# Queries from a transposed x, centred by one matmul a group, with the norm moved into the softmax scale

### Which function is being tuned?

```python
def layernorm(x):                       # over the last axis, eps 1e-5
    return (x - mean(x)) / sqrt(var(x) + eps)
# x, ctx (32, 128, 128), mask (32, 128, 128); all float32
q = layernorm(x)
scores = where(mask, -1e9, q @ ctx^T / sqrt(128))
att = softmax(scores) @ ctx                      # per batch
x = x + tanh(g_xattn) * (att^T @ W_merge^T + b_merge)
h = layernorm(x)                                 # 4096 tokens
expert = argmax(softmax(h @ Wr))                 # 8 experts, one a token
out = x + tanh(g_ffn) * p_max * (gelu(h @ W1[expert] + b1[expert]) @ W2[expert] + b2[expert])
```

### What does the change do?

x is also loaded transposed (a ninth array, `x_t`, features on the partitions, 2 MB more to read). One f32 matmul a group with a constant matrix (identity minus 1/128) subtracts the mean over the features from four batches of it, so that nothing is normalised ahead of the scores and nothing is transposed. The inverse deviation r1 of each token, which is a row of the scores, enters as the scale of the softmax's Exp, and the bias is the negated row maximum times r1 (`shift_scores`, VectorE). r1 of groups 1 and up comes from GpSimd, that of group 0 from ScalarE. The order of the loads, of the constants and of the steps on each engine is changed to go with it; the merge weights stay on VectorE in all rounds.

```diff
-                dst, src, done = {"mask": (mk, mask, mk_in), "ct": (ct, ctx_t, ct_in), "cn": (cn, ctx_n, cn_in)}[what]
+                dst, src, done = {"mask": (mk, mask, mk_in), "qt": (xt_in, x_t, qt_in), "ct": (ct, ctx_t, ct_in), "cn": (cn, ctx_n, cn_in)}[what]
                 sp.dma_start(dst[:, bs, :], src[:, bs, :]).then_inc(done[i], 16)
             def load_x(i):
                 bs = slice(XLOADS[i][0] * G, XLOADS[i][1] * G)
                 sp.dma_start(xs[:, bs, :], x[:, bs, :]).then_inc(x_in[i], 16)
+            load_in("qt", 0)
+            load_in("ct", 0)
             load_x(0)
+            sp.dma_start(wm_wr_sb[:, :], wm_wr).then_inc(small_in, 16)
+            load_in("qt", 1)
             load_x(1)
-            load_in("ct", 0)
-            sp.dma_start(wm_wr_sb[:, :], wm_wr).then_inc(small_in, 16)
+            for what, i in [("cn", 0), ("ct", 1), ("qt", 2)]:
+                load_in(what, i)
             load_x(2)
-            load_in("cn", 0)
-            load_in("ct", 1)
+            for what, i in [("cn", 1), ("mask", 2), ("ct", 2), ("cn", 2), ("qt", 3)]:
+                load_in(what, i)
             load_x(3)
-            for what, i in [("cn", 1), ("mask", 2), ("ct", 2), ("cn", 2)]:
-                load_in(what, i)
+            load_in("mask", 3)
+            load_in("ct", 3)
             load_x(4)
-            for what, i in [("mask", 3), ("ct", 3), ("cn", 3)]:
-                load_in(what, i)
+            load_in("cn", 3)
...
-            nc.gpsimd.memset(ident[:, :], 0.0)
+            nc.gpsimd.memset(ones_b[:, :], 1.0).then_inc(ones_up, 1)
+            nc.gpsimd.memset(center[:, :], -1.0 / D)
             nc.gpsimd.memset(ident_b[:, :], 0.0)
             nc.gpsimd.memset(eps[:, :], EPS)
             nc.gpsimd.memset(epsd[:, :], EPS * D)
-            nc.gpsimd.memset(ones_b[:, :], 1.0)
+            nc.gpsimd.memset(ident[:, :], 0.0)
...
-            for m in (ident, ident_b):
-                nc.gpsimd.affine_select(out=m[:, :], in_=m[:, :], compare_op=ALU.not_equal, fill=1.0,
-                                        base=0, pattern=[[-1, P]], channel_multiplier=1)
+            for m, fill in ((center, 1.0 - 1.0 / D), (ident_b, 1.0), (ident, 1.0)):
+                nc.gpsimd.affine_select(out=m[:, :], in_=m[:, :], compare_op=ALU.not_equal, fill=fill,
+                                        base=0, pattern=[[-1, P]], channel_multiplier=1).then_inc(ident_up, 1)
...
-                pool.wait_ge(var1, g - 1)
+                pool.wait_ge(var1, g)
...
             merge_bias()
+            rstd_q(1)
             rstd_q(2)
-            rstd_q(3)
             mask_bias(2)
             mask_bias(3)
             first_indirect()
+            rstd_q(3)
             mask_bias(4)
             mask_bias(5)
             rstd_q(4)
-            mask_bias(6)
-            mask_bias(7)
-            rstd_q(5)
             for g in range(NG):
                 scatter(g)
+                if g < 3:
+                    rstd_q(5 + g)
                 if g < 2:
-                    rstd_q(6 + g)
+                    mask_bias(6 + g)
...
-            def norm_q(g, js=range(G)):
-                sc.wait_ge(shift1, g + 1)
-                if g >= 2:
-                    sc.wait_ge(q_turned, g - 1)
-                for j in js:
-                    b = G * g + j
-                    nc.scalar.activation(qn[:, g % 2, D * j:D * j + D], xs[:, b, :], ACT.Identity,
-                                         bias=nmr1[:, b:b + 1], scale=r1[:, b:b + 1]).then_inc(normed1, 1)
-
             def q_copy(g):
-                sc.wait_ge(q_turned, g + 1)
+                sc.wait_ge(q_centered, g + 1)
                 if g >= 2:
                     sc.wait_ge(scored, g - 1)
                 nc.scalar.copy(qt[:, g % 2, :], q_ps[:, :]).then_inc(q_up, 1)
             def softmax_exp(g):
-                sc.wait_ge(max_up, g + 1)
+                sc.wait_ge(shift_up, g + 1)
                 if g >= 2:
                     sc.wait_ge(mixed, g - 1)
                 for j in range(G):
                     js = slice(S * j, S * j + S)
                     last = nc.scalar.activation(prob[:, g % 2, js], s_ps[g % 2][:, js], ACT.Exp,
-                                                bias=nmax[:, g % 2, j:j + 1],
+                                                bias=shift[:, g % 2, j:j + 1], scale=r1[:, G * g + j:G * g + j + 1],
                                                 accum_out=rsum[:, g % 2, j:j + 1])
...
+            def rstd_first():
+
+                sc.wait_ge(aggr1, 1)
+                nc.scalar.activation(ve1[:, 0:G], ag1[:, 0:G, 1], ACT.Ln, bias=epsd[:, 0:1],
                                      scale=float(D)).then_inc(log1, 1)
-                sc.wait_ge(log1, g + 1)
-                nc.scalar.activation(r1[:, bs], ve1[:, bs], ACT.Exp, scale=-0.5).then_inc(rstd0, 1)
+                sc.wait_ge(log1, 1)
+                nc.scalar.activation(r1[:, 0:G], ve1[:, 0:G], ACT.Exp, scale=-0.5).then_inc(rstd0, 1)
             nc.scalar.preload_act_table_set("natural_log_exp_and_others")
             nc.scalar.dma_start(mk[:, 0:G, :], mask[:, 0:G, :]).then_inc(mk_in[0], 16)
             nc.scalar.dma_start(gates_b_sb[:, :], gates_b.partition_broadcast(P)).then_inc(gates_in, 16)
             nc.scalar.dma_start(mk[:, G:2 * G, :], mask[:, G:2 * G, :]).then_inc(mk_in[1], 16)
-            sc.wait_ge(ident_up, 1)
-            rstd_first(0)
-            norm_q(0, range(0, G // 2))
             q_copy(0)
+            sc.wait_ge(ident_up, 3)
+            rstd_first()
             sc.wait_ge(gates_in, 16)
             nc.scalar.activation(exp_2g[:, :], gates, ACT.Exp, scale=2.0).then_inc(exp_2g_up, 1)
-            rstd_first(1)
-            norm_q(1, range(0, G // 2))
+            q_copy(1)
             softmax_exp(0)
-            q_copy(1)
             mix_copy(0)
-            norm_q(2, range(0, G // 2))
             softmax_exp(1)
-            norm_q(2, range(G // 2, G))
             q_copy(2)
             for i in range(2, NG + 2):
-                if i == 2:
-                    x1_copy(0)
-                    mix_copy(1)
-                if i + 1 < NG:
-                    norm_q(i + 1, range(0, G // 2))
-                if 2 < i:
-                    x1_copy(i - 2)
-                if i + 1 < NG:
-                    norm_q(i + 1, range(G // 2, G))
+                x1_copy(i - 2)
                 rstd_h(i - 2)
-                if 2 < i < NG + 1:
+                if i < NG + 1:
                     mix_copy(i - 1)
                 if i < NG:
                     softmax_exp(i)
...
-            def shift_q(g):
-
-                bs = slice(G * g, G * g + G)
-                if g < 2:
-                    dve.wait_ge(rstd0, g + 1)
-                else:
-                    dve.wait_ge(rstd1, g - 1)
-                nc.vector.scalar_tensor_tensor(nmr1[:, bs], ag1[:, bs, 0], -1.0, r1[:, bs], ALU.mult,
-                                               ALU.mult).then_inc(shift1, 1)
-
-            def norm_half(g):
-
-                for j in range(G // 2, G):
-                    b = G * g + j
-                    nc.vector.tensor_scalar(qn[:, g % 2, D * j:D * j + D], xs[:, b, :], ag1[:, b, 0:1], r1[:, b:b + 1],
-                                            ALU.subtract, ALU.mult).then_inc(normed0, 1)
-
             def row_max(g):
                 dve.wait_ge(scored, g + 1)
                 if g >= 2:
                     dve.wait_ge(exp_up, g - 1)
                 nc.vector.tensor_reduce(nmax[:, g % 2, :], s_ps[g % 2][:, :].rearrange("p (b k) -> p b k", b=G), AX, ALU.max,
                                         negate=True).then_inc(max_up, 1)
+
+            def shift_scores(g):
+
+                if g == 0:
+                    dve.wait_ge(rstd0, 1)
+                else:
+                    dve.wait_ge(rstd1, g)
+                dve.wait_ge(max_up, g + 1)
+                nc.vector.tensor_tensor(shift[:, g % 2, :], nmax[:, g % 2, :], r1[:, G * g:G * g + G],
+                                        ALU.mult).then_inc(shift_up, 1)
...
             stats_q(0)
             aggregate_q(0)
-            shift_q(0)
-            norm_half(0)
-            stats_q(1)
-            aggregate_q(1)
-            shift_q(1)
+            row_max(0)
+            shift_scores(0)
             dve.wait_ge(exp_2g_up, 1)
             then(nc.vector.tensor_scalar(exp_2g1[:, :], exp_2g[:, :], 1.0, None, ALU.add))
             then(nc.vector.reciprocal(inv_2g1[:, :], exp_2g1[:, :]))
             nc.vector.tensor_scalar(tg[:, :], inv_2g1[:, :], -2.0, 1.0, ALU.mult, ALU.add).then_inc(gates_up, 1)
-            row_max(0)
-            norm_half(1)
             dve.wait_ge(gates_up, 1)
             dve.wait_ge(small_in, 16)
             nc.vector.tensor_scalar(wmg[:, :], wmt, tg[:, 0:1], None, ALU.mult)
-            stats_q(2)
+            stats_q(1)
             invert_sums(0)
             merge_weights(0)
+            aggregate_q(1)
+            stats_q(2)
```

(91 more changed lines are left out.)

### What did one profiled run look like?

One profiled execution on the slowest core, in us unless ns is written; L12 is line 12 of the kernel. 1 busy time (PEld: TensorE's weight loads), 2 busy tenths in 40 slices (PEclk: granted clock), 3 DMA queues, 4 the chain that ended last, 5 costly groups with the idle time before them and its releaser, 6 DMA issues. The chain is left out here.

```text
span 149.4 us, 4109 instructions
## 1 busy us (share of the span) xinstructions
PE 129.0 (86%) x1080; PEld 118.7 (79%) x1085; DVE 119.1 (80%) x549; ACT 110.1 (74%) x381; POOL 92.2 (62%) x126
## 2 busy tenths in 40 slices
PE   0998799979879889515999999999999999999991
PEld 0365587878869877414999999999999999999980
DVE  0579878999998889969998999888788788788620
ACT  3364877989789574344688888888888888888760
POOL 7348883388787777776822785555555555555563
PEclk9999999999999999955799999999999999999998
DMA  4899999997111111115431332222222222200010
GB/s 120 187 411 402 421 440 431 424 371 170 58 41 37 58 56 55 60 55 124 114 80 54 77 92 87 74 57 76 68 62 68 68 72 65 73 35 18 35 32 0
DMA packets 12150, 19.54 MB, mean 131 GB/s; under 512 B 2241, under 2 KB 8900, under 8 KB 11616
## 3 DMA queue, kind: packets, MB, share of 16 engines
q1 hardware_dynamic: 9392, 14.72, 29.4%
q0 software_dynamic: 2304, 4.37, 8.6%
q10 hardware_dynamic: 432, 0.20, 0.7%
HBM read 14.36 MB, written 5.37 MB: 132 GB/s over the span
## 5 line engine op out<-in xcount | busy, mean ns | idle before, releaser
L475 POOL DMA_INDIRECT out<-ob,oidx x39 | 39.5, 1013 | 33.4 <-DVE ob L913 31.6
L616 ACT ACTIVATE act<-bank,w1s 128x128 f32<-128x128 f32 x156 | 44.5, 369 | 10.5 <-PE bank L1200 10.3
L1200 PE MATMUL bank<-htt,w1s 128*128 128x128 f32 x312 | 42.7, 281 | 0.0
L1213 PE MATMUL bank<-w2s,act 128*128 128x128 f32 x312 | 41.3, 275 | 0.3 <-ACT act L616 0.3
L1200 PEld LDWEIGHTS bank<-htt,w1s 128*128 128x128 f32 x312 | 39.3, 198 | 0.3 <-ACT htt L607 0.3
L433 POOL DMA_INDIRECT table<-rows,slot x32 | 32.4, 1012 | 11.0 <-issue 10.2
L1213 PEld LDWEIGHTS bank<-w2s,act 128*128 128x128 f32 x312 | 38.0, 192 | 0.5 <-ACT act L616 0.5
L895 DVE COPY w1s<-w 128x516 f32 x39 | 18.1, 465 | 9.6 <-ACT act L616 8.3
L600 ACT ACTIVATE hln<-hx 128x128 f32<-128x128 f32 x39 | 19.7, 507 | 1.7 <-DMA hx<-table 1.7
L899 DVE COPY w2s<-w 128x512 f32 x39 | 19.1, 489 | 0.0
L913 DVE SCALAR_TENSOR_TENSOR ob<-bank,gp,xz 128x128 f32<-128x128 f32 x39 | 13.2, 339 | 4.2 <-PE bank L1213 4.2
(11 more groups left out here) (142 smaller groups left out, 203.2 us busy)
## 6 DMA issues: line engine op xcount, KB each, us to landing
hx<-table SPq DMA_DIRECT2D x39, 67.0 KB, 2.1
w<-in_w SPq DMA_DIRECT2D x1, 2064.0 KB, 18.4
w<-in_w SPq DMA_DIRECT2D x1, 2048.0 KB, 22.6
xs<-in_x SPq DMA_DIRECT2D x3, 512.0 KB, 7.3
ct<-in_ctx_t SPq DMA_DIRECT2D x1, 1024.0 KB, 11.3
cn<-in_ctx_n SPq DMA_DIRECT2D x1, 1024.0 KB, 13.8
out<-ob,oidx POOLq DMA_INDIRECT x39, 2.3
table<-zrow SPq DMA_DIRECT2D x1, 536.0 KB, 27.3
```

Source lines behind the costliest of these rows:

```text
L475: nc.gpsimd.indirect_dma_start(out=out, out_offset=bass.IndirectOffsetOnAxis(ap=oidx[u][:, 0:1].bitcast(U32), axis=0), in_=ob[u][:, :], in ...
L616: last = nc.scalar.activation(act[u][:, cs], up_ps[u][:, cs], ACT.Gelu, bias=w1s[u][:, F + c:F + c + 1])
L1200: last = nc.tensor.matmul(up_ps[u][:, cs], w1s[u][:, cs], htt[u][:, :], start=True, stop=True)
L1213: last = nc.tensor.matmul(dn_ps[u][:, 0:D], act[u][:, cs], w2s[s % STEP][:, cs], start=(c == 0), stop=(c == FC - 1))
```

### What were the times without the change?

| | |
|---|---|
| time, median of 3 runs | 150.8 us (150.69 to 151.58) |
| profiled execution, its own time | 151.26 us |
| span of its instructions | 149.4 us |
| busy: TensorE / VectorE / ScalarE / GpSimd | 129.0 / 119.1 / 110.1 / 92.2 us |
| attention rounds, about 12 to 62 us: VectorE busy in 32 to 38 us | 5.60 of 6.00 us |
| ScalarE and TensorE busy in the same stretch | 5.31 and 5.05 us |
| last value of the first tile table written (VectorE) | 63.9 us |
| first tile load issued, first tile normalised from | 66.2 us, 68.6 us |
| TensorE's granted clock: to 62 us, 66 to 70 us, 70 us to the end | 1.00, 0.50, 0.97 |

### What happened to the run time?

New time over old: 1.0145, so slower.

In the first measurement the changed kernel took 153.45 us (median of 4 runs, 152.78 to 153.80), the kernel before 151.19 us (4 runs, 150.69 to 151.66): a ratio of 1.0145, interval 1.0088 to 1.0202, so slower by 2.2 us. Measured again in more runs it took 151.92 us (11 runs, 150.84 to 152.95) beside 151.60 us (20 runs), a ratio of 1.0008, interval 0.9971 to 1.0046, which is no measurable difference. All medians, run counts and ratios in this document are those of the undisturbed, fast runs (each measurement's slower ones, none to five, are left out), and a ratio need not be exactly the quotient of two medians.

A forecast was written before the change was run, and what follows sets the result against it. It took VectorE, idle only 0.2 us of a 6.3 us middle round, to bound the attention rounds. Start +0.8, rounds +0.3 and late wait -0.5 us summed to +0.6 us: 151.4 us, range 149.7 to 153.4.

The forecast's parts named there:

- +0.6 us forecast: Whole kernel: 0.8 us lost at the start plus 0.3 in the rounds, minus 0.5 given back late.
- The start gets worse: Start: x of group 0 loads third, delaying statistics, gates and bias copies; first residual slips up to 1.8 us, +0.8 stays.
- The centring and early scores save nothing: Start: centring and early scores gain 0 us, since the statistics are what come last.
- the next round has slack for half of the slip: Round after the first residual: absorbs half of the slip of up to 1.8 us, leaving +0.8 us.
- The wait for GpSimd's inverse deviation: Start: group 1's new rstd stands behind GpSimd's 3.6 us bias chain, delaying group 1's shift and the bias copies.
- ScalarE's time comes off a side track: Attention rounds: removing about 1.8 us of norms per round shortens nothing; the mix copy stands behind x1's statistics.
- 0 to 0.1 us a round: Attention rounds: net cost of the shift's wait and the f32 matmul, up to 0.5 us over five rounds.
- the way to a slower kernel: Softmax: Exp with scale takes 487 instead of 366 ns, up to 3 us in six rounds, giving 154 us.
- One f32 matmul of 0.9 us instead of 0.63 us of transposes: TensorE, each round: four transposes (0.63 us) become one 128x512 f32 matmul, estimated at 0.9 us.
- The late wait of 1.1 us gives back 0.5 us: Late round: VectorE waits 1.1 us for TensorE; the change should give back about 0.5 us.
- The untouched tiles: Expert tiles, 70 to 149 us: unchanged, so only the moment the rounds hand over can move the end.

### Why was the prediction right and where it was wrong?

The forecast was 151.4 us with a range of 149.7 to 153.4: a slightly slower kernel. The first measurement, a ratio of 1.0145, means 153.0 us from the 150.8 of before; eleven further runs, at a ratio of 1.0008, mean 150.9 us. Both lie in the range, though the four first runs themselves had a median of 153.45 us, just above it. The +0.6 us forecast stand between +2.2 us, which the repeat did not confirm, and a difference that more runs cannot tell from none. Most of the steps in between fell, and their errors cancelled: that the number fits is luck.

**The main cause, outright.** Two effects have to be kept apart, the change itself and the moment at which TensorE's clock came back. The change itself costs little, 0.3 us by the medians and 0.7 us by the traces, because a gain at the start and a loss in the later rounds nearly cancel. With TensorE kept busy by 24 plain matmuls in the gap between rounds and tiles, so that its granted clock stayed at 1.00 there, the kernel before took 150.69 us and the changed one 151.03 us (spans 148.6 and 149.3 us). In that pair the changed kernel is 1.21 us ahead at the second residual (the residual is x plus the merged attention, once a round) (1.92 us in the first pair of profiles) and takes 1.90 us more from there to the eighth (2.44 us in the first pair). Exp's scale per partition is the largest part of this loss: with the scale alone taken out (such a kernel leaves out the inverse deviation) it took 149.43 instead of 151.03 us, and 1.04 of the 1.90 us were gone. The other 0.86 us were not taken apart. Of the 0.5 us more in the first pair, 0.4 us lie in one round, in which a shift of VectorE (the product of row maximum and inverse deviation) took 0.61 instead of 0.16 us beside a mask multiplication of GpSimd.

The rest of the first measured 2.2 us is not a price of the change that a repeat bears out. In the first pair of profiles 1.3 of the 1.4 us between the spans arose between the fourth and the sixth tile, where TensorE's clock came back from 1.2 to 2.4 GHz at 73.1 us before and at 75.9 us after. When the same changed kernel was profiled again the clock came back at 74.6 us, the span was 0.7 us shorter, and over 11 runs the kernel was not measurably slower. For the other three of the first four runs this is not shown. They have no trace, their spans were 151.2 to 152.0 us beside the 150.8 us of the profiled one, and two of the three had a mean granted clock (0.971 and 0.972) above that run's 0.966. Why all four lay high stays open.

The steps of the forecast, in short, and what came of each:

**The start gets worse: x of group 0 is the third load and lands at 8.8 us, the first residual slips by up to 1.8 us, 0.8 us of it stay.** Wrong, in the arrival of x and so in sign. The third load of the old order was there at 8.82 us, and the forecast gave the new third load, x, the same time; it was there at 6.78 us, and at 6.16 to 6.63 us in the other five traces of the changed kernel and its variants. The early loads moved faster (313 instead of 187 GB/s in the second fortieth of the span), which was not taken apart. The gates were ready at 9.4 us instead of 9.9, because VectorE no longer has the statistics and the shift of group 1 ahead of them, so GpSimd's bias chain also began earlier, and the new shift of group 1 ran at 14.43 us and not at 17. The wait for GpSimd's inverse deviation that was forecast is there, but it is 0.23 us. The first residual came 0.70 us earlier (0.26 us in the second trace, 0.02 us in the pair with filler), never later.

**The centring and early scores save nothing, and the next round has slack for half of the slip.** Wrong, and this is the change's one clear gain. From the first to the second residual the kernel before took 7.31 us and the changed one 6.09 to 6.13 us. In the trace before, the merge matmuls started at 23.36 us, behind transposes that waited for ScalarE's norms, and the row maximum of group 2 at 21.95 us; in the changed kernel they started at 21.49 and 20.14 us. Whether the missing norms or the new order of TensorE's steps did it was not separated.

**ScalarE's time comes off a side track.** Right for the middle rounds, not for the round just named. ScalarE does 8.5 us less work (101.6 instead of 110.1 us busy), and no round behind the second residual became shorter than before.

**0 to 0.1 us a round, because VectorE bounds it.** Wrong: the round from the fourth to the fifth residual went from 6.30 us to 7.01 and, in the second trace of the changed kernel, 6.61 us, the next from 6.12 to 6.62 and 6.61 us. VectorE was nearly full before, but the pace is now set by a ring through both engines: row maximum, shift, four Exps, inverse sums, merge weights, VectorE's list, next row maximum. The forecast saw the shift's 0.1 to 0.2 us in it, but priced Exp as before. It named an Exp as slow as Identity (487 ns) as the way to a slower kernel, at 3 us: the mechanism was right, the size was 456 ns against 366. That is 1.34 us from the first residual to the eighth in each of the two pairs of traces with and without the scale; at the tile table they differ by 1.66 and 1.89 us, but x also arrived 0.35 us earlier in both traces without it. The Trainium skill has this price: "ScalarE: Activation LUTs", section "What ACT_TABLE_LOAD costs", says that each [128,1] pointer operand adds about 93 ns to an ACTIVATE. The traces agree with 90 ns (456 against 366, and 367 again with the scale out).

**One f32 matmul of 0.9 us instead of 0.63 us of transposes.** Undersized (the 0.9 us had no row behind it), and off the path of the middle rounds. It took 1.10 us in a middle round; when it was made a bf16 matmul of 0.38 us, a middle round from row maximum to row maximum still took 6.61 us. Only the way from the first to the second residual became shorter, by 0.30 us.

**The late wait of 1.1 us gives back 0.5 us.** It did not come back: VectorE's waits in that round fell from 1.08 to 0.32 us, but the round took 6.62 us instead of 6.12, since the ring above holds there too.

**The untouched tiles.** The forecast said that only the hand-over can move the end. That put the clock at nothing without a reason: the tiles' first microseconds run at half clock until it returns, and in four traces the return did not follow the hand-over. It was at 73.1, 75.9, 74.6 and 74.1 us where the tile tables were written at 63.71, 64.21, 64.17 and 62.51 us. Without the filler, 1.66 us gained at the table by leaving out the scale became 0.90 us by the spans of the two traces and 0.7 us by the medians.

### What carries over to other kernels?

Moving a normalisation into the scale of an Exp that must run anyway frees whole instructions, but where that Exp is in the ring that sets the pace and the norms were not, it makes the ring longer: 90 ns in each Exp cost 1.3 us from the first residual to the eighth, and 12.2 us of norms gave nothing in the middle rounds. What the change gained came from one early round, where TensorE's merge had stood behind the norms (norms and order were changed together). Look at which instructions are in the ring, not at busy time. And where TensorE pauses long enough for its clock to fall, compare kernels under filler or in many runs: here two traces of one kernel, with the tile table at the same time within 0.04 us, got the clock back 1.3 us apart and differ by 0.7 us in their spans.

### What did the runs show of the hardware?

- **The stretch at the low clock.** In all four traces without filler TensorE stood at 0.50 (1.2 GHz) for 10.2 us: from about 62.9 to 73.1 us before, 65.6 to 75.9 and 64.3 to 74.6 us in the changed kernel, 63.8 to 74.1 us without the scale. In the trace of the kernel before TensorE was busy for 0.32 us of the microsecond from 61.5 to 62.5 us and fully from there to the fall; in the first trace of the changed kernel it had been idle since about 64.1 us. In all four it was busy without a pause in the microsecond before the return. Against the table's last write the fall came 0.9 us ahead in the trace of the kernel before and 1.4 us behind in the first of the changed kernel.
- **VectorE waited for GpSimd's mask work.** The change put two mask multiplications of GpSimd among the late rounds. In the first trace of the changed kernel one of them met the shift, both from its timeline:

```profile
34.30 0.62 POOL L408 TENSOR_SCALAR mb<-mk 128x512 bf16<-128x512 uint8 x1
34.31 0.61 DVE L649 TENSOR_TENSOR shift<-nmax,r 128x4 f32<-128x4 f32 x1
```

  The shift took 0.61 instead of 0.16 us and ended with the mask operation; the Exps behind it waited 0.84 us, and the round that their sums feed, from 35.84 to 42.85 us, was 7.01 us long. In the repeat the shift ran in 0.16 us (another short instruction of VectorE met the mask operation there) and that round took 6.61 us. With the centring in bf16 the shift met it again, 0.61 us from 33.83 us on beside a mask operation from 33.82 us on. The Trainium skill, "SBUF — State Buffer", section "Who interferes with whom", says that a VectorE instruction with two inputs in SBUF contends with a GpSimd instruction that reads SBUF, and that the port pair they share is an exclusive lock. The trace agrees: the shift ended with the mask operation.
- **Filler costs little.** The 24 matmuls in the gap kept the clock at 1.00 and left the kernel before 1.0 us faster by its median (150.69 against 151.66 us) and 0.5 us by the ratio of 0.9969, with an interval that still touches 1 (0.9927 to 1.0011).
